# Two metaformer blocks on one core: the layer norms' inverse deviation moves to another engine

## The chip, the cores and the metric

One core of a Trainium2 chip runs the whole program in one launch. The metric is the device time in microseconds of one execution. Five engines work beside each other and are tied by semaphores: TensorE (PE, matrix products; its weight loads are shown as PEld), VectorE (DVE), ScalarE (ACT), GpSimd (POOL) and SyncE (SP, which here only issues transfers).

## The reference

The input is an image of 128 channels on 48 x 48 pixels, that is 2304 tokens of 128 numbers. Two blocks follow each other, each made of a mixer and a mixture of experts, and each of these four parts starts with a layer norm over the channels of a token:

```
_ln_c(v): (v - mean) / sqrt(var + 1e-6)      # ahead of the two mixers
_ln_t(v): (v - mean) / sqrt(var + 1e-5)      # ahead of the two expert layers
x = x + frequency_filter_attention(_ln_c(x))
t = t + experts_0(_ln_t(t))                  # and experts_0 itself adds its input: out = tokens + ...
x = x + diffusion_10_steps(_ln_c(x))
t = t + experts_1(_ln_t(t))                  # 8 experts, the best 2 per token, exact gelu
```

So there are four norms, 0 to 3, and between them a filter by Fourier coefficients, an expert layer, and ten steps of a diffusion whose coefficients come from depthwise convolutions.

## The kernel before

The tokens lie in SBUF as `X`, 18 tiles of 128 tokens by 128 channels; six groups `g` of three tiles are the unit of most loops. Each engine has one program, written out by hand, which it runs strictly in order; a `wait_ge` on a semaphore holds the engine until another engine's instruction has counted it up.

A norm works with one number per token, so its small tiles `lnt[:, k, :]` are 128 x 18. VectorE takes the statistics of every tile (`ln_stats`, L616, or `stat`, L731), and `norm` (L621) turns them into the variance plus eps (`lnt[:, 4]`, L628) and counts up `ln_var`. ScalarE waits for that in `std` (L384), takes the root into `lnt[:, 5]` (L386) and counts up `ln_std`. VectorE, which in between has made the mean (L629), takes the reciprocal into `lnt[:, 7]` (L631) and then the factor minus mean times reciprocal into `lnt[:, 8]` (L632), which counts up `ln_fac`. Now both engines write the normalised tokens `XN`: of each group's three tiles VectorE makes two (L635) and ScalarE the last (`norm_last`, L392, which needs the factor). TensorE transposes each group into channel order (`group_to_ch`, L961; L969 is its transpose), ScalarE copies the result out of PSUM (`evac_ct`, L397).

TensorE is kept running where it would stand still: `keep_warm` (L952, instruction L954) multiplies the identity with itself into a bank that nobody reads. Before norm 1 it does so 16 times (L1117) and, once five groups of `X` are updated, 18 times (L1119); before norm 2 18 times (L1122); before norm 3 8 and 16 times (L1238, L1240); and 28 times after norm 0's transposes (L1075).

ScalarE evaluates its functions from a table that holds a set of them. `load_table` (L388) runs a function once on one column (`warm`), so that the table is loaded at a place chosen by hand: the root's at the start, the gelu's behind norm 1, the root's behind the experts, the sigmoid's behind norm 2, the root's behind the diffusion and the gelu's behind norm 3.

The expert layer (`moe_act`, `moe_dve`, `moe_pe`, `moe_pool`) begins with the first products of TensorE and their gelus on ScalarE (L441), while VectorE works out each token's two experts and their shares (`route`, L650), of which the last result is `comb` (L691). TensorE transposes that (L994) before the shares can be applied. Pool makes part of the remainders of a split into two floats (`hlo`, L300), and issues the transfers that add the norm's output to `X` (`residual`, L287).

Pool's program in order: memsets; the first two of four matrices of the convolution's weights (`tap_matrices`, L329, instruction L331), of which the second waits for norm 0's output; further splits; the additions of the mixer's result to `X` (L354); the experts' remainders; the transfers of the diffusion's steps (`fold`, L358); the split of the second layer's weights (L284); and the second layer's remainders.

Of the kernel before, what the change touches and what calls it, by code (L numbers as in the profile page):

```python
# [17 lines left out]
P = 128  # L18
T = N // P
# [35 lines left out]
def program(nc, x_d, wq_d, wv_d, bqv_d, dft_d, syn_d, ident_d, identb_d, sel_d, rout_d, w_d, b1_d, b2_d, pick_d,  # L55
# [5 lines left out]
    with ctx:  # L61
        def sb(name, shape, dt=f32, on=ctx):
            return on.enter_context(nc.sbuf_tensor(name, shape, dt))
# [30 lines left out]
        lnt = sb("lnt", [P, 9, T])  # L94
# [15 lines left out]
        part = sb("part", [K9 * E, 2, 2, C])  # L110
        partb = sb("partb", [K9 * E, 2, C], bf16)
        warm = sb("warm", [P, 16])


        with ExitStack() as mixer:
# [26 lines left out]
        with ExitStack() as conv:  # L142
# [19 lines left out]
        pool_step = sem("pool_step")  # L162
        whi_ready, wsplit = sem("whi_ready"), sem("wsplit")
        dve_step = sem("dve_step")
        ln_var, ln_std, ln_fac, ln_dve, ln_act = (sem("ln_var"), sem("ln_std"), sem("ln_fac"), sem("ln_dve"),
                                                  sem("ln_act"))
        tr_done, ct_ready, chi_ready, clo_ready = sem("tr_done"), sem("ct_ready"), sem("chi_ready"), sem("clo_ready")
        v_done = sem("v_done")
        q_ready = sem("q_ready")
# [110 lines left out]
        @block.gpsimd  # L280
        def _(pool):
            def split_weights(l):
                pool.wait_ge(whi_ready, l + 1)
                nc.gpsimd.tensor_tensor(wlo[:, :, :, :], wraw[:, :, :, :], whi[:, :, :, :].bitcast(f32),  # L284
                                        SUB).then_inc(wsplit, 1)

            def residual(l):  # L287
                pool.wait_ge(ln_dve, G * (2 * l + 2))
                pool.wait_ge(ln_act, G * (2 * l + 2))
                for t in (slice(0, T // 2), slice(T // 2, T)):  # L290
                    nc.gpsimd.dma_start(flat(X[:, t, :]), flat(XN[:, t, :]), accum_op=ADD).then_inc(moe[l]["res_done"], 16)

            def moe_pool(l):
                m = moe[l]
                residual(l)
                for u in range(UNITS):
                    if not on_dve(u):
                        w = width(u // E)
                        pool.wait_ge(m["hi_ready"], u + 1)
                        nc.gpsimd.tensor_tensor(hlo[:, u % 4, 0:w], hs[:, u % 4, 0:w],  # L300
                                                hhi[:, u % 4, 0:w].bitcast(f32), SUB).then_inc(m["lo_pool"], 1)

            nc.gpsimd.memset(warm[:, 0:1], 1.0).then_inc(warm_set, 1)
            nc.gpsimd.memset(ones[:, :], 1.0)
            for e in range(E):
                nc.gpsimd.memset(ernk[:, e:e + 1], float(E - e))
            chain = [0]

            def link(ins):
                chain[0] += 1  # L310
                ins.then_inc(pool_step, 1)
                pool.wait_ge(pool_step, chain[0])

            def bf16_part(out, src, n, col):
                rest = part[0:n]
                tt, ts = nc.gpsimd.tensor_tensor, nc.gpsimd.tensor_scalar
                for k in range(BP - 1):
                    link(nc.gpsimd.tensor_copy(partb[0:n], src))
                    link(ts(rest[:, k], partb[0:n], pick[0:n, col, k:k + 1], None, MUL))
                    link(tt(rest[:, k], src, rest[:, k], ADD))  # L320
                    src = rest[:, k]
                nc.gpsimd.tensor_copy(out, src).then_inc(parts_ready, 1)

            for buf in (fpad[:, :, :], *(f[:, :, :].bitcast(f32) for f in fstack)):
                nc.gpsimd.memset(buf[:, 0:HP:HP - 1, :], 0.0)
                last = nc.gpsimd.memset(buf[:, 1:1 + H, 0:WP:WP - 1], 0.0)
            last.then_inc(pads_done, 1)

            def tap_matrices(h, k, one, part):  # L329
                n = 2 * PETAPS  # L330
                nc.gpsimd.tensor_tensor(taps[:, h, k].rearrange("p t (j m) -> p (t j) m", j=2),  # L331
                                        one.unsqueeze(1).to_broadcast([P, n, HC]),
                                        part[:, n * h:n * (h + 1)].bitcast(f32).unsqueeze(2).to_broadcast([P, n, HC]),
                                        MUL).then_inc(taps_ready, 1)

            pool.wait_ge(ld_conv, 16)
            link(nc.gpsimd.tensor_copy(csthi[:, :], cst))
            pool.wait_ge(ld_id, 16)
            nc.gpsimd.tensor_tensor(both[:, :], ident[:, 0:HC], ident[:, HC:C], ADD)
            link(nc.gpsimd.tensor_tensor(cstlo[:, :], cst, csthi[:, :].bitcast(f32), SUB))  # L340
            tap_matrices(0, 0, both[:, :], csthi)
            pool.wait_ge(ln_dve, G)
            tap_matrices(1, 0, both[:, :], csthi)
            pool.wait_ge(ld_bias, 16 * 3)
            bf16_part(bqvb[:, :, :], bqv[:, :, :], BP, 0)
            pool.wait_ge(coef_ready, 1)
            pool.wait_ge(parts_ready, 1)
            tap_matrices(0, 1, ident[:, half(0)], cstlo)
            split_weights(0)
            bf16_part(b2b[:, :, :], b2[:, :, :], K9 * E, 1)  # L350
            tap_matrices(1, 1, ident[:, half(1)], cstlo)
            for g in range(G):
                pool.wait_ge(mul_ready, g + 1)
                nc.gpsimd.tensor_tensor(flat(X[:, gtile(g), :]), flat(X[:, gtile(g), :]), value[:, gcol(g)],  # L354
                                        ADD).then_inc(x1_ready, 1)
            moe_pool(0)

            def fold(c, dst, src, done):  # L358
                nc.gpsimd.dma_start(pslot(c, dst), pslot(c, src), accum_op=ADD).then_inc(done, 16)  # L359

            def sides(k):
                pool.wait_ge(pd_col, CH * k + 1)
                fold(0, LEFT, RIGHT, pd_side[0])
                pool.wait_ge(pd_col, CH * k + 2)
                fold(1, LEFT, RIGHT, pd_side[1])
                pool.wait_ge(pd_side[0], 16 * (k + 1))
                fold(0, LEFT, HERE, pd_line0)
                pool.wait_ge(pd_row, CH * k + 2)
                fold(1, ABOVE, BELOW, pd_tall1)
                pool.wait_ge(pd_col, CH * k + 3)  # L370
                fold(2, LEFT, RIGHT, pd_side[2])

            for k in range(STEPS):
                sides(k)
            pool.wait_ge(pd_row, CH * STEPS)
            split_weights(1)
            moe_pool(1)


        @block.scalar  # L380
        def _(act):
            loads = []

            def std(li):  # L384
                act.wait_ge(ln_var, li + 1)
                nc.scalar.activation(lnt[:, 5, :], lnt[:, 4, :], ACT.Sqrt).then_inc(ln_std, 1)  # L386

            def load_table(func):  # L388
                loads.append(func)
# [89 lines left out]
            nc.scalar.activation(bnt[:, 1, :], bnt[:, 0, :], ACT.Sqrt).then_inc(bnstd, 1)  # L479
            act.wait_ge(ld_id, 16)  # L480
            nc.scalar.copy(identr[:, :], ident[:, :]).then_inc(identr_ready, 1)
            std(0)
            to_ch(0)
            for g in range(G):
                act.wait_ge(qtr_done, g + 1)
# [2 lines left out]
            for g in range(G + 1):  # L488
# [7 lines left out]
                if g >= 1:  # L496
                    act.wait_ge(pow_ready, g)
                    nc.scalar.activation(magn[:, gcol(g - 1)], absx[:, gcol(g - 1)], ACT.Sqrt).then_inc(mag_ready, 1)
            std(1)
            to_ch(1)  # L500
            load_table(ACT.Gelu)
            moe_act(0)
            load_table(ACT.Sqrt)
            std(2)
            act.wait_ge(pads_done, 1)
            to_ch(2)
            load_table(ACT.Sigmoid)
# [79 lines left out]
            new_state(STEPS // 2 - 1, 0, hB)  # L587
            for g in range(G):
                mixed(g)
            load_table(ACT.Sqrt)  # L590
            std(3)
            to_ch(3)
            load_table(ACT.Gelu)
            moe_act(1)


# [1 line left out]
        def _(dve):  # L598
# [22 lines left out]
            def norm(li, eps):  # L621
                me, qe, mo, qo = (stats[:, :, k] for k in (1, 2, 4, 5))
                tt(lnt[:, 0, :], me, mo, ADD)
                tt(lnt[:, 1, :], me, mo, SUB)
                link(tt(lnt[:, 2, :], qe, qo, ADD))
                ts(lnt[:, 2, :], lnt[:, 2, :], 1.0 / C, eps, MUL, ADD)
                link(tt(lnt[:, 3, :], lnt[:, 1, :], lnt[:, 1, :], MUL))
                stt(lnt[:, 4, :], lnt[:, 3, :], 0.25, lnt[:, 2, :], MUL, ADD).then_inc(ln_var, 1)  # L628
                ts(lnt[:, 6, :], lnt[:, 0, :], 0.5, None, MUL)  # L629
                dve.wait_ge(ln_std, li + 1)  # L630
                link(nc.vector.reciprocal(lnt[:, 7, :], lnt[:, 5, :]))  # L631
                stt(lnt[:, 8, :], lnt[:, 0, :], -0.5, lnt[:, 7, :], MUL, MUL).then_inc(ln_fac, 1)  # L632
                for g in range(G):
                    for t in range(GT * g, GT * (g + 1) - 1):
                        last = ts(XN[:, t, :], X[:, t, :], lnt[:, 6, t:t + 1], lnt[:, 7, t:t + 1], SUB, MUL)  # L635
                    last.then_inc(ln_dve, 1)
# [681 lines left out]
```

## Time and profile before

| | |
|---|---|
| runs | 441.41, 443.53, 443.12 us; median 443.12 |
| the profiled execution | 441.41 us, of which the span is 439.6 |
| granted TensorE clock | 0.997 of full speed |
| TensorE, VectorE busy | 408.6 us, 348.9 us |
| ScalarE, Pool busy | 228.0 us, 151.8 us |
| table loads of ScalarE | 6, 1.283 us each |

The span runs from the first to the last instruction that the profile holds; the rest of the time lies around it. An engine's busy time counts its work, not its waits, and TensorE's holds the filler of `keep_warm` too. Where an engine stood idle, the profile names the instruction of another that ended the idle time.

### The profile page before, as it was taken

The numbers are of one execution on the slowest core, as the hardware profiler recorded it, in microseconds if no ns is written. First come the engines' busy times: TensorE is split into PE (matmuls) and PEld (weight loads), VectorE is DVE, ScalarE is ACT, GpSimd is POOL, SyncE is SP. The second block draws the span as 40 slices with busy tenths as digits, with TensorE's granted clock in tenths as the row PEclk, the third lists the DMA queues.
The fourth block names the chain that finished last, engine by engine and source line by source line (L and its number), as shares of the span: only waits on it lengthen the run. The fifth ranks groups of instructions, "written<-read, shape, count | busy, mean of one in ns | idle before, by whom it ended". The sixth has DMA issues, their size and how long they took to land.

```text
span 439.6 us, 5853 instructions
## 1 busy us (share of the span) xinstructions
PE 408.6 (93%) x2076; PEld 309.6 (70%) x2076; DVE 348.9 (79%) x600; ACT 228.0 (52%) x544; POOL 151.8 (35%) x159
## 2 busy tenths in 40 slices
PE   0899998999998999998999999999999998999995
PEld 0686796677766899997756666666666696677763
DVE  5954888665576899997998999999999788654564
ACT  2646057777764999672123322332223368777672
POOL 4609811455572000002132233322332501355663
PEclk9999999999999999999999999999999999999998
DMA  8302005000000000003576797777977505000001
GB/s 257 127 1 68 30 1 109 1 0 1 0 0 2 2 0 1 0 1 58 107 128 119 137 168 141 130 128 139 179 126 132 103 1 110 0 18 1 25 19 48
DMA packets 14415, 28.79 MB, mean 65 GB/s; under 512 B 1892, under 2 KB 6959, under 8 KB 14071
## 3 DMA queue, kind: packets, MB, share of 16 engines
q0 software_dynamic: 7776, 22.02, 27.6%
q1 hardware_dynamic: 6092, 6.24, 4.5%
q10 hardware_dynamic: 522, 0.21, 0.2%
q8 instruction: 15, 0.25, 0.2%
q14 instruction: 10, 0.08, 0.1%
HBM read 5.26 MB, written 1.18 MB: 15 GB/s over the span
## 4 chain that ended last, share of the span: by engine, by line
PE 72%; DVE 13%; ACT 7%; DMA 3%; issue 3%; POOL 2%; POOLq 0%; SPq 0%; DVEq 0%
PE B L1176 23%; PE B L1133 10%; PE B L954 6%; PE B L957 6%; PE B L959 5%; PE B L958 5%; PE B L1004 3%; DMA prod<-prod 2%; DVE prod L902 2%; PE B L1184 2%; PE B L1183 2%; PE B L969 2%; ACT hhi L447 1%; PE B L1068 1%; POOL hlo L300 1%
## 5 line engine op out<-in xcount | busy, mean ns | idle before, releaser
L300 POOL TENSOR_TENSOR hlo<-hs,hhi 128x460 fp32r<-128x460 f32 (+1 forms) x56 | 67.0, 1200 | 69.0 <-ACT hhi L447 68.8
L1176 PE MATMUL B<-prod,ident 128*128 128x384 f32 x240 | 85.0, 492 | 2.5 <-DVE prod L902 1.8
L359 POOL DMA_DIRECT2D prod<-prod x40 | 33.9, 848 | 144.5 <-DVE prod L902 135.6
L716 DVE TENSOR_TENSOR hs<-hg,B 128x460 f32<-128x460 f32 (+1 forms) x80 | 49.4, 632 | 24.8 <-PE B L1004 24.4
L1176 PEld LDWEIGHTS B<-prod,ident 128*128 128x128 f32 x240 | 43.8, 189 | 33.7 <-DVE prod L902 8.1
L441 ACT ACTIVATE hg<-B,b 128x460 f32<-128x460 f32 (+1 forms) x80 | 51.3, 645 | 27.9 <-PE B L959 27.7
L1133 PE MATMUL B<-fstack,taps 128*128 128x384 f32 x288 | 52.9, 344 | 0.0
L1133 PEld LDWEIGHTS B<-fstack,taps 128*128 128x128 f32 x288 | 52.0, 188 | 0.0
L447 ACT CAST hhi<-hs 128x460 fp32r<-128x460 f32 (+1 forms) x80 | 45.3, 572 | 7.3 <-DVE hs L716 6.9
L902 DVE TENSOR_TENSOR prod<-hA,stepc 128x2304 f32<-128x2304 f32 (+1 forms) x20 | 42.5, 2156 | 5.7 <-issue 3.8
L954 PE MATMUL B<-ident 128*128 128x128 f32 x336 | 44.4, 285 | 0.9 <-POOL X L354 0.9
L902 DVE TENSOR_TENSOR prod<-hB,stepc 128x2304 f32<-128x2304 f32 (+1 forms) x20 | 42.5, 2156 | 1.1 <-ACT hB L577 0.3
L954 PEld LDWEIGHTS B<-ident 128*128 128x128 f32 x336 | 41.4, 199 | 2.0 <-POOL X L354 1.1
L957 PE MATMUL B<-chi,whi 128*128 128x460 f32 (+1 forms) x80 | 40.7, 508 | 0.8 <-ACT hg L441 0.3
L957 PE MATMUL B<-hhi,whi 128*128 128x460 f32 (+1 forms) x80 | 33.5, 419 | 3.2 <-POOL hlo L300 3.1
L721 DVE TENSOR_TENSOR hlo<-hs,hhi 128x462 fp32r<-128x462 f32 (+1 forms) x24 | 17.9, 744 | 18.0 <-ACT hhi L447 17.8
L571 ACT COPY hB<-B 128x8 f32<-128x8 f32 x30 | 5.2, 173 | 48.2 <-PE B L1176 47.9
L958 PE MATMUL B<-hlo,whi 128*128 128x460 f32 (+1 forms) x80 | 29.8, 372 | 0.0
L959 PE MATMUL B<-chi,wlo 128*128 128x460 f32 (+1 forms) x80 | 29.7, 372 | 0.0
L959 PE MATMUL B<-hhi,wlo 128*128 128x460 f32 (+1 forms) x80 | 29.7, 371 | 0.0
L958 PE MATMUL B<-clo,whi 128*128 128x460 f32 (+1 forms) x80 | 29.7, 371 | 0.0
L1004 PE MATMUL B<-combT,sel 72*128 72x460 bf16 (+1 forms) x80 | 28.9, 369 | 0.8 <-DVE hs L716 0.8
(186 smaller groups left out, 763.9 us busy)
## 6 DMA issues: line engine op xcount, KB each, us to landing
prod<-prod POOLq DMA_DIRECT2D x40, 384.0 KB, 4.3
XN<-XN POOLq DMA_DIRECT2D x10, 384.0 KB, 4.5
X<-XN POOLq DMA_DIRECT2D x4, 576.0 KB, 6.5
wraw<-w_in SPq DMA_DIRECT2D x2, 1024.0 KB, 7.8
X<-x_in SPq DMA_DIRECT2D x6, 192.0 KB, 4.6
dft<-dft_in SPq DMA_DIRECT2D x1, 850.5 KB
out<-X SPq DMA_DIRECT2D x3, 256.0 KB, 2.3
syn<-syn_in SPq DMA_DIRECT2D x1, 567.0 KB
```

Source lines behind the costliest of these rows:

```text
L300: nc.gpsimd.tensor_tensor(hlo[:, u % 4, 0:w], hs[:, u % 4, 0:w], hhi[:, u % 4, 0:w].bitcast(f32), SUB).then_inc(m["lo_pool"], 1)
L441: nc.scalar.activation(hg[:, u % AHEAD, 0:w], B[4 + u % 2][:, 0:w], ACT.Gelu, bias=b1[:, l, u % E:u % E + 1]).then_inc(m["gelu_done"], 1)
L447: nc.scalar.copy(hhi[:, u % 4, 0:w], hs[:, u % 4, 0:w]).then_inc(m["hi_ready"], 1)
L716: tt(hs[:, u % 4, 0:w], hg[:, u % AHEAD, 0:w], sbank(u)[:, 0:w], MUL).then_inc(m["hs_ready"], 1)
L902: return tt(out, state, co, MUL)
L954: mmul(B[b][:, 0:P], ident[:, :], ident[:, :], start=True, stop=True)
L957: mmul(out, ahi, bhi, start=start, stop=False)
L958: mmul(out, ahi, blo, start=False, stop=False)
L959: return mmul(out, alo, bhi, start=False, stop=stop)
L1004: mmul(sbank(u)[:, 0:width(u // E)], sel[:, u % E, :], combT[:, mcol(u // E)], start=True, stop=True).then_inc(m["spread_done"], 1)
L1133: last = mmul(bimg(bank), taps[:, h, k, first + q, :], src, start=(q == 0 and k == 0), stop=(q == n - 1 and k == 1))
L1176: ins = mmul(B[g][:, 0:GN], ident[:, :], pslot(c, k)[:, h:h + GN], start=False, stop=last)
```

## The change

The root on ScalarE and the reciprocal on VectorE become one instruction of Pool, which takes the variance to the power -0.5, the exponent coming from a tile filled once. `lnt[:, 7]` holds the same quantity as before. The table loads are at other places: the gelu's stands ahead of norm 1 and ahead of norm 3, the two later ones of the root are gone, and the root's table is still loaded at the start, for the batch norm and the mixer. VectorE waits for the mean (L629) explicitly, as the wait of the reciprocal is gone.

```
+        minus_half = sb("minus_half", [P, T])
...
 (Pool)
+            def rstd(li):
+                pool.wait_ge(ln_var, li + 1)
+                nc.gpsimd.tensor_tensor(lnt[:, 7, :], lnt[:, 4, :], minus_half[:, :], ALU.pow).then_inc(ln_rstd, 1)
...
+            nc.gpsimd.memset(minus_half[:, :], -0.5)
...
             tap_matrices(0, 0, both[:, :], csthi)
+            rstd(0)
             pool.wait_ge(ln_dve, G)
             tap_matrices(1, 0, both[:, :], csthi)
...
+            rstd(1)
             moe_pool(0)
+            rstd(2)
...
             split_weights(1)
+            rstd(3)
             moe_pool(1)
 (ScalarE)
-            def std(li):
-                act.wait_ge(ln_var, li + 1)
-                nc.scalar.activation(lnt[:, 5, :], lnt[:, 4, :], ACT.Sqrt).then_inc(ln_std, 1)
...
-            std(0)
             to_ch(0)
...
-            std(1)
+            load_table(ACT.Gelu)
             to_ch(1)
-            load_table(ACT.Gelu)
             moe_act(0)
-            load_table(ACT.Sqrt)
-            std(2)
             act.wait_ge(pads_done, 1)
             to_ch(2)
...
-            load_table(ACT.Sqrt)
-            std(3)
+            load_table(ACT.Gelu)
             to_ch(3)
-            load_table(ACT.Gelu)
             moe_act(1)
 (VectorE, in norm)
                 stt(lnt[:, 4, :], lnt[:, 3, :], 0.25, lnt[:, 2, :], MUL, ADD).then_inc(ln_var, 1)
-                ts(lnt[:, 6, :], lnt[:, 0, :], 0.5, None, MUL)
-                dve.wait_ge(ln_std, li + 1)
-                link(nc.vector.reciprocal(lnt[:, 7, :], lnt[:, 5, :]))
+                link(ts(lnt[:, 6, :], lnt[:, 0, :], 0.5, None, MUL))
+                dve.wait_ge(ln_rstd, li + 1)
                 stt(lnt[:, 8, :], lnt[:, 0, :], -0.5, lnt[:, 7, :], MUL, MUL).then_inc(ln_fac, 1)
```

## Rows read from the trace of the kernel before

**Rows 1.** The page, busy time: engine, us, share of the span, instructions.

```profile
PE 408.6 (93%) x2076; PEld 309.6 (70%) x2076; DVE 348.9 (79%) x600; ACT 228.0 (52%) x544; POOL 151.8 (35%) x159
```

**Rows 2.** Chain of waits at norm 0 (start, us, what); Pool's timeline row before it.

```profile
9.62 0.19 DVE lnt L628
...
9.83 0.23 ACT lnt L386
...
10.08 0.28 DVE lnt L631
...
10.38 0.19 DVE lnt L632
...
17.86 7.79 PE B L954 x56
...
5.28 3.19 POOL L331 TENSOR_TENSOR taps<-both,csthi 128x1792 fp32r<-128x1792 f32 x1
```

**Rows 3.** Timeline around norm 1: start, us, engine, line, operation, [idle before, releaser].

```profile
54.44 1.00 POOL L354 TENSOR_TENSOR X<-X,value 128x384 f32<-128x384 f32 x1 [0.16 <-DVE value L820]
...
55.50 4.29 PE L954 MATMUL B<-ident 128*128 128x128 f32 x36 [0.94 <-POOL X L354]
...
58.19 0.18 DVE L628 SCALAR_TENSOR_TENSOR lnt<-lnt 128x18 f32<-128x18 f32 x1
...
58.40 0.22 ACT L386 ACTIVATE lnt<-lnt 128x18 f32<-128x18 f32 x1 [13.67 <-DVE lnt L628]
...
58.95 0.18 DVE L632 SCALAR_TENSOR_TENSOR lnt<-lnt 128x18 f32<-128x18 f32 x1
...
59.77 0.31 PEld L969 LDWEIGHTS B<-ident,XN 128*128 128x128 f32 x3 [0.18 <-DVE XN L635]
```

**Rows 4.** Timeline around norm 2.

```profile
137.69 1.28 ACT L390 ACT_TABLE_LOAD   x1
...
138.12 4.10 PEld L954 LDWEIGHTS B<-ident 128*128 128x128 f32 x36
...
140.98 0.22 ACT L386 ACTIVATE lnt<-lnt 128x18 f32<-128x18 f32 x1 [1.79 <-DVE lnt L628]
...
141.53 0.18 DVE L632 SCALAR_TENSOR_TENSOR lnt<-lnt 128x18 f32<-128x18 f32 x1
...
142.41 0.31 PEld L969 LDWEIGHTS B<-ident,XN 128*128 128x128 f32 x3 [0.20 <-DVE XN L635]
```

**Rows 5.** Timeline around norm 3.

```profile
345.47 4.53 POOL L284 TENSOR_TENSOR wlo<-wraw,whi 128x2048 fp32r<-128x2048 f32 x1 [1.60 <-DVE CT L915]
...
352.28 5.44 PEld L954 LDWEIGHTS B<-ident 128*128 128x128 f32 x48
...
355.67 0.22 ACT L386 ACTIVATE lnt<-lnt 128x18 f32<-128x18 f32 x1 [2.20 <-DVE lnt L628]
...
356.22 0.18 DVE L632 SCALAR_TENSOR_TENSOR lnt<-lnt 128x18 f32<-128x18 f32 x1
...
357.63 0.36 PEld L969 LDWEIGHTS B<-ident,XN 128*128 128x128 f32 x3
```

**Rows 6.** Timeline behind norm 1, first gelus and the wait for the gates.

```profile
67.02 1.28 ACT L390 ACT_TABLE_LOAD   x1
...
68.42 1.20 ACT L441 ACTIVATE hg<-B,b 128x462 f32<-128x462 f32 x2
...
74.81 1.20 PE L994 MATMUL B<-identb,comb 128*72 128x128 bf16 x18 [0.90 <-DVE comb L691]
```

**Rows 7.** Pool's groups by form: line, operation, shapes, count, busy us, mean ns.

```profile
L331 POOL TENSOR_TENSOR taps<-both,csthi 128x1792 fp32r<-128x1792 f32 x2 | 6.4, 3190 | 5.3 <-DVE XN L635 5.3
...
L339 POOL TENSOR_TENSOR both<-ident 128x64 f32<-128x64 f32 x1 | 0.3, 317 | 1.0 <-DMA ident<-ident_in 1.0
L340 POOL TENSOR_TENSOR cstlo<-par,csthi 128x56 fp32r<-128x56 f32 x1 | 0.3, 304 | 0.0
```

More of the change, by code:

```diff
@@ L164, in program @@
         dve_step = sem("dve_step")
-        ln_var, ln_std, ln_fac, ln_dve, ln_act = (sem("ln_var"), sem("ln_std"), sem("ln_fac"), sem("ln_dve"),
-                                                  sem("ln_act"))
+        ln_var, ln_rstd, ln_fac, ln_dve, ln_act = (sem("ln_var"), sem("ln_rstd"), sem("ln_fac"), sem("ln_dve"),
+                                                   sem("ln_act"))
         tr_done, ct_ready, chi_ready, clo_ready = sem("tr_done"), sem("ct_ready"), sem("chi_ready"), sem("clo_ready")
```

## The prediction, made blind

> **What bounds the kernel now.** I read four views. The page first: TensorE is occupied for 93% of the span and Pool for 35%, so Pool has room and TensorE sets the pace, though part of what it does is filler multiplications that only keep it running [rows 1]. Then the chain of waits, in order of time, at each of the four norms: what stands there decides whether a shorter or longer norm reaches the end at all. Then the timeline around each norm, for the idle time and its releaser. Last the groups by form on Pool, for a price.
>
> In the chain at norm 0 the reader sees the short path itself: the variance (L628, from 9.62), the root on ScalarE (L386), the reciprocal on VectorE (L631), the factor (L632, from 10.38) [rows 2]. From the start of L628 to the start of L632 it is 0.76 us; L628 takes 0.18 of that, so 0.58 us lie between variance and factor. The same 0.76 stands at norm 1 (58.19 to 58.95) [rows 3], and L386 starts 0.55 us before L632 at all four norms (9.83 and 10.38, 58.40 and 58.95, 140.98 and 141.53, 355.67 and 356.22) [rows 2 to 5]. This 0.58 us, four times, is all that the arithmetic of the change can touch.
>
> How much of it is on the path differs. At norm 0 the chain runs through it; what follows (six groups of transposes, then 7.79 us of filler on TensorE) starts when the norm's output lets it, so a shift passes on whole [rows 2]. At norms 1 and 2 filler runs on TensorE while the norm is worked out, and the two finish nearly together: TensorE's loads wait 0.18 us for the normalised tokens at norm 1 and 0.20 us at norm 2 [rows 3, 4]. So an earlier norm gains at most these 0.18 and 0.20 us, as the filler then ends last, and a later norm costs its whole delay. At norm 3 there is no wait: the filler's loads fill the engine from 352.28 for 5.44 us, to 357.72, and the transposes' loads start at 357.63 within them [rows 5]. At norm 1 the transposes start 0.82 us after L632, at norm 2 0.88 [rows 3, 4]; with 0.85 after 356.22 the tokens of norm 3 could be had from 357.07, so it has 0.56 us to spare, gains nothing when earlier and costs only what exceeds 0.56.
>
> **The change part by part.** *Removed.* Root, reciprocal and two hand-overs: the 0.58 us above, each time.
>
> *Added.* One power on Pool, 128 partitions by 18 columns, and two hand-overs. A hand-over from Pool is seen where an addition ends at 54.44 + 1.00 = 55.44 and TensorE, which waits for it, starts at 55.50: 0.06 us [rows 3]. I take 0.06 in both directions, 0.12 in all. With p for the power's duration, each norm changes by d = p + 0.12 - 0.58 = p - 0.46 us. The whole is S = d at norm 0, d at norms 1 and 2 (not below -0.18 and -0.20), and at norm 3 what of d exceeds 0.56.
>
> *The price p.* The trace has no power. The lower end is a subtraction: Pool's TENSOR_TENSOR of 56 columns takes 304 ns and one of 1792 columns 3190 ns [rows 7], so (3190 - 304) / 1736 = 1.66 ns a column over a fixed 0.21 us, and 18 columns would take 0.24 us. The upper end is the longest instruction that Pool has in the trace, 4.53 us [rows 5]. Between ends so far apart the nearest row by engine, instruction and width is the 304 ns one, but a power is more than one pass over its columns. I allow sixteen times the column price of a subtraction, 0.21 + 18 x 16 x 0.00166 = 0.69 us, and call it 0.7: an estimate, the sixteen being my choice. Then d = 0.24 us, and S = 3 x 0.24 = +0.7 us, with nothing at norm 3.
>
> The Trainium skill ("GPSIMD Engine Reference", section 3.1) says that data-dependent branching costs this engine about 12 cycles an element. If the power were that, 18 columns at 1.2 GHz would be 0.18 us on top of the fixed time, an estimate of 0.39 us, and the sum would be three times -0.07, or -0.2 us; no row shows such a loop.
>
> *What the pow waits behind on Pool.* It is in order there. At norm 0 the tap matrix ends at 5.28 + 3.19 = 8.47, 1.33 us before the variance is ready at 9.80 [rows 2]. At norm 1 the additions before it feed the very statistics that it waits for, so Pool is free. At norm 2 the last remainder of the experts feeds the last products, which feed X and its statistics, so again it is free. At norm 3 the split of the weights ends at 345.47 + 4.53 = 350.00, and the variance is ready around 355.65 [rows 5]: 5.65 us to spare. Behind the waiting power stand, in turn, the next tap matrix (which waits for the norm's output anyhow), the residual's transfers (the same), the folds of the step loop (tens of us later) and again the residual: none is delayed by more than d. The extra memset at the start falls into Pool's wait for its first load. All of this costs nothing; if the cover at norm 0 went, the power would start later by what the tap matrix overran.
>
> *VectorE.* L629 now is waited for before the factor. It starts right after L628 and is done while the power runs: nothing.
>
> *Table loads.* Two loads of the root's table go, and the loads of the gelu's table stand ahead of norms 1 and 3. The one at norm 2 takes 1.28 us, from 137.69, and ScalarE is then still idle for 1.79 us until the variance comes [rows 4]; before norm 3 it idles 2.20 us, before norm 1 13.67 us [rows 3, 5]. So removing a load there gains nothing, and an early gelu table is hidden. What moves out from behind the norm is the load at 67.02, with the first gelu 1.40 us later, at 68.42 [rows 6]. But the gelus are not what ends last there: TensorE next stands idle 0.90 us at 74.81 for the gates that VectorE works out (comb), not for a gelu [rows 6]. Nothing again, twice; if that cover went, at most 1.40 us each.
>
> *Sum.* On the profiled execution's own time, 441.41 us (the span of 439.6 and 1.8 around it): 442.1 us. The median of the runs shown is 443.12, 1.71 us above that execution, and the runs spread from 441.41 to 443.53; against that median the forecast is 443.8 us.
>
> **The rivals.** *The power is dear (slower).* From p = 1.15 us on, d is 0.69, S is 3 x 0.69 + 0.13 = 2.2 us, 0.5% of the time; I take 0.5% as what a measurement of this kernel can tell from no change. The mechanism is the same everywhere: VectorE and ScalarE wait for Pool between variance and factor, and TensorE runs out of filler. At 2 us d is 1.54 and S = 4.62 + 0.98 = 5.6 us, so 448.7 us; at the upper end of 4.53 it is 12.2 + 3.5 = 15.7 us, so 459 us. For it speaks that a power needs a logarithm and an exponential, of which no row of Pool gives an idea; against it, that only 18 columns pass.
>
> *The first power pays extra (slower).* By the rows, a first use costs nothing: Pool's first TENSOR_TENSOR (64 columns, 317 ns) lies on the line of the other two, 0.21 + 64 x 0.00166 = 0.316 [rows 7]. As a mechanism of this kernel it would strike once, at norm 0, where a delay passes on whole; bounded by Pool's longest row, 4.53, it gives 443.8 + 4.5 = 448.3 us. The Trainium skill ("GPSIMD Engine Reference", section 2.1) says that the first call of a freshly loaded kernel on that engine pays about 6 us for loading its code; by that it would be an estimate of 449.8 us. The trace does not show such a load.
>
> *The power is as cheap as a subtraction.* p = 0.24, d = -0.22, S = -0.22 - 0.18 - 0.20 = -0.6 us: 442.5 us. For it speaks that the nearest row is this instruction on this engine; it remains within 0.5%.
>
> *The table loads were on the path (faster).* The two gelu loads would give up 1.40 us each, with the cheap power 2.8 + 0.6 = 3.4 us: 439.7 us. Against it stand the releasers: VectorE's gates end last before 74.81.
>
> **How the numbers follow.** Forecast, a power between about 0.45 and 1.15 us: 0.38. As cheap as a subtraction: 0.20. Both are within 0.5%: 0.58. A dear power: 0.33, and the first-use extra 0.05: slower 0.38. Table loads on the path: faster 0.04. The range starts at 441.5, the cheap case (442.5) less about 1 us for the spread of the runs, and ends at 451, where p is 2.5 us (S = 6.1 + 1.5 = 7.6); this leaves out the dearest powers and the table case, some 2 in 10. Cases of both signs hold most of the chance; the forecast's own range is 443.0 to 445.3.
>
> **What would show it.** In the changed profile: four rows of a power on Pool, 128x18, with their mean (0.7 us forecast), and L628 to L632's successor at 0.18 + 0.12 + p. TensorE's idle before the transposes at norms 1 and 2 grows from 0.18 and 0.20 by d; norm 3 shows none while p stays under 1.02. Four table loads instead of six, and the wait for comb ahead of the transposes of the gates unchanged. The forecast is wrong if the power takes over 1.15 us, if the first is longer than the others, or if the route's wait gives way to a gelu.

## The result, and where the time went

The changed kernel takes 459.75 us (median of 4 runs) against 443.32 for the kernel before: a ratio of 1.0405, 95% interval 1.0314 to 1.0496. It is 4% slower; that ratio is of the means, which hold one run of 465.54 us at a mean granted clock of 0.963, beside three of 459 to 460 at 0.977 to 0.981. The forecast was 443.8 us with a range to 451, so the time lies outside the range. The profiled execution of the changed kernel took 459.52 us, with a span of 457.7 against 439.6, so 18.1 us are to be found between the two traces.

The first place to look is the power itself. From the view of the instructions that touch `lnt` (count, then shortest, median and longest in ns, first and last start):

```profile
L290 POOL TENSOR_TENSOR lnt<-lnt,minus_half x4: 3238/3244/3249, 10.6 to 371.2; 128x18 f32<-128x18 f32 x4
```

Four powers of 3.24 us each, where 0.7 was forecast. The timeline around norm 1 shows what that does (it answers to [rows 3]):

```profile
58.37 4.29 PE L953 MATMUL B<-ident 128*128 128x128 f32 x36 [0.93 <-POOL X L361]
...
61.08 0.18 DVE L628 SCALAR_TENSOR_TENSOR lnt<-lnt 128x18 f32<-128x18 f32 x1
...
61.34 3.25 POOL L290 TENSOR_TENSOR lnt<-lnt,minus_half 128x18 f32<-128x18 f32 x1 [1.73 <-DVE lnt L628]
64.69 0.18 DVE L631 SCALAR_TENSOR_TENSOR lnt<-lnt 128x18 f32<-128x18 f32 x1 [3.35 <-POOL lnt L290]
...
65.55 0.53 PE L968 MATMUL B<-ident,XN 128*128 128x128 f32 x3 [2.89 <-ACT XN L400]
```

From the variance (61.08) to the factor (64.69) it is 3.61 us, where [rows 3] have 0.76, so each norm is 2.85 us later. The filler (L953) ends at 62.66, and TensorE then has nothing to do for 2.89 us. The same idle row stands at norm 2 and, shorter by what norm 3 had to spare, at norm 3 (to be held against [rows 4, 5]):

```profile
157.40 0.52 PE L968 MATMUL B<-ident,XN 128*128 128x128 f32 x3 [2.88 <-ACT XN L400]
...
375.37 0.52 PE L968 MATMUL B<-ident,XN 128*128 128x128 f32 x3 [2.00 <-ACT XN L400]
```

That explains some 11 of the 18 us. The rest shows in the table of stretches around norm 1: from:to and length in us, then busy us (instructions) of PE, PEld, DVE, ACT and POOL, then the granted clock of TensorE as a share of 2.4 GHz, DMA share, GB/s. First before, then after:

```profile
59.80:62.00 2.20, 2.09 (x17) 1.88 (x18) 2.20 (x10) 1.88 (x6) 0.00 (x0) 1.00 0.00 0
62.00:64.00 2.00, 2.00 (x21) 2.00 (x19) 1.61 (x4) 2.00 (x6) 0.00 (x0) 1.00 0.03 8
64.00:66.00 2.00, 2.00 (x21) 2.00 (x20) 0.84 (x3) 1.78 (x5) 0.37 (x1) 1.00 0.00 0
```

```profile
63.00:65.50 2.50, 0.00 (x0) 0.00 (x0) 0.81 (x4) 0.59 (x2) 1.58 (x1) 1.00 0.00 0
65.50:67.00 1.50, 1.34 (x11) 1.17 (x11) 1.50 (x7) 1.18 (x4) 0.00 (x0) 1.00 0.00 0
67.00:69.00 2.00, 2.00 (x13) 2.00 (x12) 1.89 (x6) 1.65 (x5) 0.00 (x0) 0.60 0.04 8
69.00:71.00 2.00, 2.00 (x11) 2.00 (x11) 0.56 (x1) 1.10 (x3) 0.00 (x0) 0.50 0.00 0
...
81.00:83.00 2.00, 2.00 (x7) 1.49 (x6) 2.00 (x17) 1.29 (x2) 0.00 (x0) 0.50 0.00 0
83.00:86.00 3.00, 2.90 (x11) 2.03 (x10) 1.86 (x11) 2.03 (x4) 0.00 (x0) 0.75 0.01 3
```

The column to read is the clock. It is 1.00 throughout before; after the change it falls to 0.50 (1.2 GHz) soon after the idle stretch and stays there until about 84 us. TensorE, busy all the time, then gets through 11 instructions in 2 us instead of 21. From the first transposes of norm 1 to the transposes of the gates (L994 before, L993 after), 59.80 to 74.81 is 15.0 us before, and 65.55 to 87.00 is 21.45 us after: 6.4 us more. That the clock is the cause of these is at this point argued; the experiment with more filler tests it.

| place | read from | us |
|---|---|---|
| norm 0 | variance to factor, 0.76 to 3.62 | +2.9 |
| norm 1 | variance to first transposes, 1.61 to 4.47 | +2.9 |
| behind norm 1 | first transposes to the gates' transposes, 15.0 to 21.4 | +6.4 |
| norm 2 | variance to first transposes, 1.67 to 4.52 | +2.8 |
| norm 3 | variance to first transposes, 2.29 to 4.45 | +2.2 |
| the rest of the trace | 18.1 less the sum above | +0.9 |

### The profile page after: what moved, and what is told of

Read it like the earlier page. It is cut to its first block, busy times and chain, and to the rows that moved or that the text cites. A ratio compares the mean times of both kernels' runs of the same rounds, so it can differ in the third digit from the quotient of the medians.

```text
span 457.7 us, 5850 instructions
## 1 busy us (share of the span) xinstructions
PE 415.9 (91%) x2076; PEld 316.5 (69%) x2076; DVE 346.6 (76%) x596; ACT 224.9 (49%) x536; POOL 165.3 (36%) x164
## 4 chain that ended last, share of the span: by engine, by line
PE 65%; DVE 14%; ACT 7%; DMA 5%; POOL 4%; issue 3%; POOLq 0%; SPq 0%; DVEq 0%; ACTq 0%
PE B L1175 20%; PE B L1132 10%; PE B L956 6%; PE B L958 6%; PE B L957 6%; DMA prod<-prod 4%; PE B L953 3%; POOL lnt L290 3%; PE B L1003 3%; DVE prod L901 2%; PE B L968 2%; PE B L985 2%; DVE stats L618 2%; PE B L1183 2%; PE B L1182 2%
## 5 line engine op out<-in xcount | busy, mean ns | idle before, releaser
L953 PE MATMUL B<-ident 128*128 128x128 f32 x336 | 45.3, 287 | 0.9 <-POOL X L361 0.9
L953 PEld LDWEIGHTS B<-ident 128*128 128x128 f32 x336 | 41.8, 200 | 2.0 <-POOL X L361 1.1
L956 PE MATMUL B<-chi,whi 128*128 128x460 f32 (+1 forms) x80 | 41.7, 522 | 0.4
L968 PE MATMUL B<-ident,XN 128*128 128x128 f32 x72 | 15.4, 338 | 25.1 <-ACT XN L400 25.1
L957 PE MATMUL B<-clo,whi 128*128 128x460 f32 (+1 forms) x80 | 30.8, 385 | 0.0
L958 PE MATMUL B<-chi,wlo 128*128 128x460 f32 (+1 forms) x80 | 30.8, 385 | 0.0
L720 DVE TENSOR_TENSOR hlo<-hs,hhi 128x462 fp32r<-128x462 f32 (+1 forms) x24 | 16.8, 700 | 18.0 <-ACT hhi L453 17.8
L400 ACT ACTIVATE XN<-X,lnt 128x128 f32<-128x128 f32 x24 | 11.7, 502 | 37.8 <-DVE lnt L631 37.8
```

The lines of the kernel that those rows point to most:

```text
L953: mmul(B[b][:, 0:P], ident[:, :], ident[:, :], start=True, stop=True)
L956: mmul(out, ahi, bhi, start=start, stop=False)
L957: mmul(out, ahi, blo, start=False, stop=False)
L958: return mmul(out, alo, bhi, start=False, stop=stop)
```

## The experiments

Theory A was that the power's own duration is the cause, directly (10.8 us of delay) and by the idle time that it leaves on TensorE, which lowers the clock behind it (6.4 us). The rivals put the 6.4 us on the moved table loads, on the sparse work behind the norm, or on several delays together.

**A cheap instruction in the power's place.**

```
-   nc.gpsimd.tensor_tensor(lnt[:, 7, :], lnt[:, 4, :], minus_half[:, :], ALU.pow)
+   nc.gpsimd.tensor_tensor(lnt[:, 7, :], minus_half[:, :], minus_half[:, :], MUL)
...
-   nc.gpsimd.memset(minus_half[:, :], -0.5)
+   nc.gpsimd.memset(minus_half[:, :], -0.2)
```

This kernel leaves out the inverse deviation: every token is scaled by the same constant, 0.04.

> Each power on Pool is replaced by a multiplication of two constant tiles of the same size at the same place (the norms are scaled by a constant, so the output is not the reference's); hand-overs, order and table loads are those of the change. Theory A, the power's own 3.24 us is the whole loss and all that follows from it: 442.7 us, between 0.6 us faster than before and the same, four Pool rows of about 0.24 us in place of 3.24, TensorE at full granted clock behind norm 1. Rival B, the loss behind norm 1 comes from the moved table loads or the order on Pool: the half clock behind norm 1 stays, and with it about 6 us: 449 us.

Measured: 442.38 us beside 443.26 for the kernel before; ratio 0.9995, interval 0.9964 to 1.0025, so no difference is seen. Its rows:

```profile
L290 POOL TENSOR_TENSOR lnt<-minus_half x4: 220/220/221, 10.0 to 355.1; 128x18 f32<-128x18 f32 x4
```

```profile
PEclk9999999999999999999999999999999999999999
```

The second is the granted clock over 40 slices of the span: full everywhere. The multiplication takes 0.22 us; the place on Pool, the hand-overs and the four table loads together neither cost nor gain anything that can be measured. The loss is the power's, with what follows from its length.

**More filler ahead of norm 1.**

```
             pe.wait_ge(x1_ready, G - 1)
-            keep_warm(18)
+            keep_warm(30)
```

> The changed kernel with 30 instead of 18 filler multiplications ahead of norm 1's transposes (12 x 0.238 = 2.9 us more), and nothing else. Theory A, the half clock behind norm 1 came because TensorE stood idle for 2.89 us there: full clock behind norm 1 and about 6.4 us less than the changed kernel, 453.3 us. Rival B, the clock falls for the sparse work behind the norm and not for the idle time: no difference, 459.7 us.

Measured: 458.64 us, ratio to before 1.0338, only 1.1 us less than the changed kernel. By the time alone rival B would stand. The clock says otherwise: behind norm 1 it is now full, and it falls behind norm 3 instead, where the idle time of 2.00 us is still open.

```profile
65.37 0.52 PE L968 MATMUL B<-ident,XN 128*128 128x128 f32 x3 [0.21 <-ACT XN L400]
...
80.37 1.20 PE L993 MATMUL B<-identb,comb 128*72 128x128 bf16 x18 [0.94 <-DVE comb L690]
...
367.38 0.52 PE L968 MATMUL B<-ident,XN 128*128 128x128 f32 x3 [2.00 <-ACT XN L400]
```

From the first transposes of norm 1 to the gates' transposes it is 15.0 us again (65.37 to 80.37), as in the kernel before, with all four powers in place. So the 6.4 us in this stretch were the clock's, and the filler alone brings the clock back there.

```profile
360.00:368.00 8.00, 6.00 (x55) 5.84 (x54) 4.56 (x24) 1.86 (x5) 3.24 (x1) 1.00 0.00 0
368.00:374.00 6.00, 6.00 (x31) 5.90 (x29) 3.28 (x10) 3.95 (x10) 0.00 (x0) 0.50 0.00 0
```

So the theory was right on norm 1 and incomplete on the rest: a mended gap leaves the next. In the profiled execution of the changed kernel the same gap of 2.00 us at norm 3 was followed by the full clock. Why it does harm only here is not shown.

**Filler at three norms.**

```
+            keep_warm(30)     # ahead of norm 1, was 18
+            keep_warm(30)     # ahead of norm 2, was 18
+            keep_warm(25)     # ahead of norm 3, was 16
```

> The changed kernel with filler for the power's delay at three norms: 30 for 18 ahead of norms 1 and 2, 25 for 16 ahead of norm 3. Theory A: full clock behind all of them, so only the delays are left, 443.3 + 2.9 + 2.9 + 2.9 + 2.2 = 454.2 us. Rival B (the half clock wanders to another place whatever is filled): 458 us or more.

Measured: 452.71 us beside 441.76 for the kernel before, 11.0 us more (ratio 1.0261, interval 1.0195 to 1.0328), at a clock of 0.999 in the profiled execution. That is the sum of the delays, 10.8 us, within the spread of the runs. Each beside its own runs of the kernel before, the filler gets back 5.5 us (16.4 over before without it, 11.0 with it) and can't get back the delays.

**The idle time without the power.**

```
             pe.wait_ge(x1_ready, G - 1)
-            keep_warm(18)
+            keep_warm(6)
```

> The kernel before, with root and reciprocal, and 6 instead of 18 filler multiplications ahead of norm 1's transposes: TensorE stands idle about 2.9 us there, but nothing is delayed and there is no power. Theory A (idle time alone halves the clock behind it): 443.3 + 6.4 = 449.7 us, half clock behind norm 1. Rival B (the power or its delay is needed): 443.3 us and full clock.

Measured: 447.94 us beside 441.76, ratio 1.0176, interval 1.0093 to 1.0259: 6.2 us for twelve multiplications less, in a kernel that has root and reciprocal. Row of the idle time and of the clock behind it:

```profile
60.35 0.52 PE L969 MATMUL B<-ident,XN 128*128 128x128 f32 x3 [2.71 <-ACT XN L394]
```

```profile
62.00:64.00 2.00, 2.00 (x14) 2.00 (x14) 1.70 (x5) 2.00 (x6) 0.00 (x0) 0.64 0.00 0
64.00:66.00 2.00, 2.00 (x11) 2.00 (x11) 0.56 (x1) 0.90 (x3) 0.00 (x0) 0.50 0.03 8
```

Neither a power nor a delay is needed: taking the filler away lowers the clock behind norm 1. The filler that looks like waste in the kernel before is worth 6 us here.

**The power at norm 1 alone, and everywhere but there.** `rstd` stays at the norms named; the others get `std`, the reciprocal and their table loads back.

> The kernel before with the power at norm 1 alone (and the gelu table ahead of that norm); root and reciprocal at the others. Theory A: 2.9 us of delay and 6.4 us of half clock, 443.3 + 9.3 = 452.6 us. Rival C, the 6.4 us need the delay of norm 0 too: 443.3 + 2.9 = 446.2 us.

Measured: 451.82 us beside 443.26, 8.6 us more (ratio 1.0193, interval 1.0140 to 1.0245), with the clock at 0.50 from 64 us. One power of four makes half of the loss, so norm 0's delay isn't needed for the lower clock, and rival C falls.

> The changed kernel with root and reciprocal back at norm 1 (and the gelu table behind that norm). Theory A: 2.9 at norm 0, 2.9 at norm 2, 2.2 at norm 3 and no half clock, 443.3 + 8.0 = 451.3 us. Rival C: the other norms lose clock as well once norm 1 is mended, 455 us or more.

Measured: the runs divide by their clock. Two, at a mean clock of 0.999 and 0.996, took 449.62 and 450.8 us, 6 to 8 us over before, near the 451.3 of theory A; the two others, at 0.981 and 0.966, took 457.32 and 461.0. Where those two lost their time is open, as neither was profiled. But the profiled execution, the one of 450.8 us, shows a lowered clock at norm 2 for some 3.4 us, from 148.0, within a gap of 2.89 us that ends at 148.63:

```profile
148.00:149.00 1.00, 0.37 (x2) 0.40 (x3) 1.00 (x5) 0.87 (x2) 0.00 (x0) 0.50 0.00 0
149.00:150.00 1.00, 1.00 (x7) 1.00 (x6) 1.00 (x5) 0.46 (x1) 0.00 (x0) 0.50 0.00 0
150.00:151.00 1.00, 1.00 (x7) 1.00 (x6) 0.98 (x4) 0.98 (x4) 0.00 (x0) 0.50 0.00 0
```

So theory A's "no half clock" missed here, if only for a short stretch: the gap at norm 2, behind which the changed kernel kept its full clock, can be followed by the lower one too.

**The power's price by size and exponent.** Nine instructions on constant tiles, in Pool's free time of the kernel before.

```
+            for n in (1, 9, 18, 36, 72, 128):
+                probe(n, 0, ALU.pow)      # exponent -0.5
+            probe(18, 1, ALU.pow)         # exponent 2
+            probe(18, 1, MUL)
+            probe(128, 1, MUL)
```

> The kernel before, with powers and multiplications of other sizes in Pool's free time after the first expert layer: exponent -0.5 on 1, 9, 18, 36, 72 and 128 columns, exponent 2 on 18, a multiplication on 18 and 128. If the power's price is by column, 18 columns cost 3.24 us, 36 about 6.3 and 1 about 0.4; if it is mostly a fixed price, 1 column costs near 3 us too. Exponent 2 costs the same if the work doesn't depend on the value. The time of the kernel stays at 443 us, since Pool is free there.

Timeline of that stretch, Pool alone (start, us):

```profile
135.43 0.97 POOL L365 TENSOR_TENSOR prbo<-prb 128x1 f32<-128x1 f32 x1
...
136.39 1.81 POOL L365 TENSOR_TENSOR prbo<-prb 128x9 f32<-128x9 f32 x1
...
138.18 3.21 POOL L365 TENSOR_TENSOR prbo<-prb 128x18 f32<-128x18 f32 x1
...
141.36 6.11 POOL L365 TENSOR_TENSOR prbo<-prb 128x36 f32<-128x36 f32 x1
...
147.44 11.87 POOL L365 TENSOR_TENSOR prbo<-prb 128x72 f32<-128x72 f32 x1
...
159.29 20.85 POOL L365 TENSOR_TENSOR prbo<-prb 128x128 f32<-128x128 f32 x1
...
180.11 5.61 POOL L365 TENSOR_TENSOR prbo<-prb 128x18 f32<-128x18 f32 x1
```

The price goes by column: (20.85 - 3.21) / 110 = 0.160 us each, over a fixed 0.3 us. Only the single column, 0.97 us where that line gives 0.46 and about 0.4 was expected, lies off it; it is also the first power of the kernel, and which of the two makes it longer was not tested. A subtraction has 1.66 ns [rows 7], so by column a power is nearly a hundred subtractions. The last row is the exponent 2 on 18 columns: 5.61 us, so the price depends on the exponent. The two multiplications behind it took 0.76 us (18 columns) and 1.21 us (128), more than the 0.22 us of the cheap instruction above; why is open. The kernel took 441.19 us in its one run, as Pool is free there.

**A version that beats both.** The traces show the opposite flaw at norm 0: there the filler itself ends last. In the kernel before, the 28 multiplications behind norm 0's transposes end at 25.65 [rows 2], while the first quantised tokens (`quant`, which TensorE transposes next) are there from 21.95 + 0.35 = 22.30, by the timeline's row of VectorE in the kernel before:

```profile
21.95 0.35 DVE L780 TENSOR_SCALAR quant<-absx 128x384 bf16<-128x384 f32 x1
```

Part of the filler goes to where TensorE is idle anyway, ahead of the first transposes:

```
             pe.wait_ge(ld_id, 16)
+            keep_warm(18)
             to_ch(0)
...
-            keep_warm(28)
+            keep_warm(12)
```

> The kernel before with 18 filler multiplications ahead of norm 0's transposes, in TensorE's idle time while the tokens arrive, and 12 instead of 28 behind them. In the trace of before the first quantised group is there at 22.3 us, and the filler holds the transposes until 25.4. If the clock is already up when the transposes begin and stays up, 2.5 to 3 us less, 440.5 us; if the thinner filler lets the clock fall in the filter, 443 us or more.

Measured: 439.59 us beside 441.76, ratio 0.9959, interval 0.9915 to 1.0002: not clear of no change. Six runs lie between 438.3 and 439.7, three, at a clock of 0.981, near 443. The repetition and a variant with 20 and 14 in their place:

> The version with 18 and 12 filler multiplications once more, beside the one with 20 and 14 on the same chip: 439.5 us, 2 to 3 us below the kernel before.

> The kernel before with 20 filler multiplications ahead of norm 0's transposes and 14 instead of 28 behind them. In the trace of the version with 18 and 12, TensorE stood idle 1.23 us ahead of the first transposes and 0.43 and 0.32 us for the quantised tokens, so the added four cost nothing there. If the runs of that version with a mean clock of 0.981 lost it through those gaps, the time is 439 us and no such run remains; if the filter's part isn't where they lose it, the spread stays and the median is about 439.5 us.

Measured beside 442.63 for the kernel before: 439.47 us with 18 and 12 (ratio 0.9929, interval 0.9890 to 0.9968) and 437.67 us with 20 and 14 (ratio 0.9877, interval 0.9836 to 0.9919; seven runs from 437.4 to 439.8). The latter is faster than both kernels, by 5 us than the one before: 1.2%, small but clear of no change. Two changes are in it, filler ahead and less filler behind; the second without the first was not run. What the four added multiplications do is not settled either. In the profiled execution with 18 and 12, one at 0.981, the granted clock over 40 slices of the span is this:

```profile
PEclk9699999999999999999999999999999977999999
```

The second slice, around the filler, stands in the faster execution of 439.59 us as well. What this one has besides is a lowered clock at norm 3 and the second experts, though there it has root, reciprocal and the whole filler of the kernel before:

```profile
349.33 5.52 PE L954 MATMUL B<-ident 128*128 128x128 f32 x48
...
354.69 0.49 PE L969 MATMUL B<-ident,XN 128*128 128x128 f32 x3
```

```profile
354.00:356.00 2.00, 1.89 (x18) 1.68 (x16) 2.00 (x9) 1.04 (x4) 0.00 (x0) 1.00 0.00 0
356.00:358.00 2.00, 2.00 (x19) 2.00 (x19) 1.44 (x4) 2.00 (x7) 0.00 (x0) 1.00 0.00 0
358.00:360.00 2.00, 2.00 (x16) 2.00 (x15) 1.03 (x2) 1.88 (x5) 0.00 (x0) 0.76 0.00 0
360.00:362.00 2.00, 2.00 (x12) 2.00 (x11) 0.64 (x2) 0.86 (x2) 1.58 (x2) 0.50 0.20 37
```

The transposes follow the filler without a wait, TensorE is busy nearly all the time, and the clock falls to 0.50 at about 359 us all the same. So an idle gap is not the only thing that comes before the lower clock. The rival that puts it on the sparse work behind the norm, refuted for norm 1, is not excluded here.

## Why the prediction was wrong, step by step

**The power's price: the step that failed.** Forecast 0.7 us, from a subtraction's row times sixteen; measured 3.24. The trace before had no row of any such function, the bounds of 0.24 and 4.53 us held it, and the value was taken from the near end because the engine, the instruction's name and the width matched. Those say nothing of the function: the price by column was wrong by a factor of six. The Trainium skill ("GPSIMD Engine Reference", section 3.1) with its 12 cycles an element for branching led to an estimate of 0.39 us, with one element to a column; measured are 0.160 us a column, an estimated 193 cycles at its 1.2 GHz, sixteen times the 12. No run here shows what the power does in them.

**The clock: a term that was missing.** The prediction named that TensorE runs out of filler and priced it as a delay. It did not ask what idle time does to the work behind it. Behind norm 1 that costs 6.4 us, more than the delays of two norms. With the measured p the prediction's own formula gives d = 2.78, S = 3 x 2.78 + 2.22 = 10.6 us and 453.7 us; filler at three norms gave 11.0 us over before, so the formula is right for the delays, and the changed kernel's other 6 us (453.7 to 459.75) are the clock. The Trainium skill ("TensorE: Matmul & The Clock Gate", Part 1) says that the array's clock is passed at half rate when the engine has been idle, and these traces agree in part: 0.50 behind gaps of 2.89, 2.71 and 2.00 us, but 1.00 behind one of 2.88 at norm 2 of the changed kernel, and 0.50 without any gap in the execution last shown.

**Where the norms lie on the path: right, the spare time of norm 3 a little low.** Norms 0, 1 and 2 pass their delay on whole (2.9, 2.9, 2.8 us). Norm 3 had been given 0.56 us to spare; it passes on 2.2 of 2.85, so it had 0.7.

**The hand-overs: slightly low.** 0.12 us forecast; with the power, 3.61 - 0.18 - 3.25 = 0.18 us. With the cheap instruction the way from variance to factor at norm 1 was 0.59 us (57.74 to 58.33), shorter than the 0.76 of root and reciprocal, but no gain shows in the time.

**The table loads: right.** Four in place of six, and by the experiment with the cheap instruction neither a gain nor a loss; TensorE still waits there for the gates, 0.97 us.

**The rivals.** *The power is dear* came true, with a chance of 0.33; its formula lacked the clock, and the range ended at p = 2.5 us. *The first power pays extra* did not: the shortest of the four took 3238 ns, the longest 3249. *Cheap as a subtraction* and *table loads on the path* fell with the rows above.

## What to carry to other kernels

An instruction that the trace does not hold is priced by what it computes, not by its name, engine and width; where the bounds are twenty-fold apart and the wait is on the path, a value picked between them is no forecast, and a probe in an engine's idle stretch settles it in one run. A delay on the path has a second price wherever TensorE's filler was cut to the old delay: lengthen the filler with it, at every such place (here that gave back 5.5 of 16.4 us), and look at the granted clock of the stretch behind, not at the mean over the span. Filler is worth the same scrutiny in the other direction: at norm 0 it ended last, and moving part of it forward gave 1.2%.

## What the runs showed of the hardware

- A power on Pool costs 0.16 us a column of 128 partitions with the exponent -0.5 (18 columns 3.21 us, 128 columns 20.85 us); with the exponent 2 the same 18 columns took 5.61 us. A multiplication of 18 columns took 0.22 us in the norm and 0.76 us behind the powers of the probe.
- At gaps of 2.0 to 2.9 us ahead of the transposes TensorE's clock falls from 2.4 to 1.2 GHz in some executions and places and not in others: behind norm 1's gap of 2.89 us it did and behind norm 2's of 2.88 it did not in the same trace. With norm 1's gap filled, it fell behind norm 3's gap of 2.00; with root and reciprocal back at norm 1, within norm 2's of 2.89. In one execution it fell behind norm 3 with no gap at all.
- Behind norm 1 the lower clock lasted about 17 us (67 to 84 us in the changed kernel), through stretches in which TensorE was busy all the time; at norm 2, with root and reciprocal back at norm 1, it lasted 3.4 us.
